# Taking the softmax denominators of one more chunk per tile from pre-added blocks

## The edit

The set of chunks with direct denominators loses the sixth chunk of each query tile. Only the very last chunk of the layer keeps them. All else follows from the list: GpSimd sums the groups 10, 11, 26, 27, 42, 43, 58 and 59 too, TensorE takes these chunks from sums, and VectorE waits for the sum instead of the denominators before it overwrites such a block.

```diff
-        DIRECT = tuple(n for n in range(T * CH) if n % CH in (5,) or n == T * CH - 1)
+        DIRECT = tuple(n for n in range(T * CH) if n == T * CH - 1)
         SUM_GROUPS = [g for g in range(GROUPS) if g // PAIRS not in DIRECT]
```

## The program it belongs to

```python
scores = jnp.einsum('bhnd,bhjcd->bhnjc', q, kc) / jnp.sqrt(jnp.asarray(Dh, dtype=q.dtype))
scores = jnp.clip(scores, -10.0, 10.0)
mask = adj_matrix.reshape(N, Nc, CHUNK)[None, None]
scores = jnp.where(mask == 0, jnp.asarray(-10.0, scores.dtype), scores)
attn = jax.nn.softmax(scores, axis=-1)
ctx = jnp.einsum('bhnjc,bhjcd->bhnd', attn, vc)
...
out = ctx @ Wo.T + bo
out = out + x
```

## Where the time went without the edit

| what | value |
|---|---|
| time, median of 3 runs | 557.73 us (555.8 to 559.07) |
| the profiled execution's own time | 558.88 us |
| its span on the slowest core | 557.1 us |
| spans of the 8 cores | 548.4 to 557.1 us |
| TensorE busy (matmul) | 518.2 us, 93% |
| VectorE busy | 431.9 us, 78% |
| ScalarE busy | 377.2 us, 68% |
| GpSimd busy | 372.8 us, 67% |

### Its profile

The page is one execution under the profiler, slowest core; times in us unless marked ns, Lnnn a source line. Parts: engine busy times, 40 slices in busy tenths (PEclk is TensorE's granted clock), DMA queues, the critical chain, the costliest instruction groups (busy, mean ns, idle before and its releaser), DMA issues.

```text
span 557.1 us, 11333 instructions; the slowest of 8 cores (548.4 to 557.1 us)
## 1 busy us (share of the span) xinstructions
PE 518.2 (93%) x4593; PEld 349.5 (63%) x4593; DVE 431.9 (78%) x651; ACT 377.2 (68%) x439; POOL 372.8 (67%) x247
## 2 busy tenths in 40 slices
PE   7989899999999999999999968739999999999994
PEld 7777534343544344433353317639999999999993
DVE  5976977777787887878869535579989999987844
ACT  3463676676777686776756712469989899899710
POOL 0044675887969989799889861063578969867640
PEclk9989999999999999999999979959999999999998
DMA  7984035554545644544413330140112011200022
GB/s 182 289 185 138 1 80 129 141 128 129 129 115 119 154 118 114 135 131 120 117 41 79 78 78 1 19 97 3 12 28 39 13 28 39 25 16 1 3 76 76
DMA packets 44756, 47.43 MB, mean 85 GB/s; under 512 B 12128, under 2 KB 28320, under 8 KB 44704
## 3 DMA queue, kind: packets, MB, share of 16 engines
q1 hardware_dynamic: 40336, 46.44, 33.4%
q10 hardware_dynamic: 4368, 0.27, 0.6%
HBM read 44.04 MB, written 2.39 MB: 83 GB/s over the span
## 4 chain that ended last, share of the span: by engine, by line
PE 66%; DMA 12%; ACT 9%; DVE 7%; issue 3%; SPq 1%; POOL 1%; DVEq 0%; ACTq 0%; POOLq 0%
PE psA L1543 23%; PE psN L1124 15%; PE psS L1111 14%; ACT ring_s L1415 7%; DMA rb_nrm<-reciprocals 4%; PE psDO L1143 3%; PE psDO L1165 3%; DMA wh<-x 2%; DMA reciprocals<-dr 2%; PE psS L1056 2%; PE psN L1056 2%; DMA xr<-ei_between 2%; DMA dr<-r_f 1%; DVE e_sb L875 1%; PE psDO L1137 1%
## 5 line engine op out<-in xcount | busy, mean ns | idle before, releaser
L1543 PE MATMUL psA<-xy,ring_p 128*128 128x195 bf16 x1024 | 175.7, 249 | 12.0 <-DVE ring_p L1460 10.9
L1543 PE MATMUL psA<-xy,ring_s 128*128 128x195 bf16 x1024 | 175.6, 249 | 0.0
L1415 ACT ACTIVATE ring_s<-eiB,xr 128x1024 int8<-128x1024 f32 x112 | 118.0, 1134 | 0.0
L1543 PEld LDWEIGHTS psA<-xy,ring_p 128*128 128x128 fp8e4 x1024 | 100.4, 98 | 12.8 <-issue 10.6
L875 DVE SCALAR_TENSOR_TENSOR e_hi<-psS,mask 128x1024 f32<-128x1024 f32 x72 | 87.1, 1217 | 18.7 <-PE psS L1111 18.6
L1543 PEld LDWEIGHTS psA<-xy,ring_s 128*128 128x128 fp8e4 x1024 | 100.3, 98 | 0.2
L758 ACT ACTIVATE e_hi<-e_hi 128x1024 f32<-128x1024 f32 x72 | 74.6, 1054 | 33.8 <-DVE e_hi L875 32.8
L526 POOL TENSOR_TENSOR e_sums<-e_hi 128x1024 f32<-128x1024 f32 x30 | 71.9, 2399 | 11.6 <-ACT e_hi L758 11.6
L758 ACT ACTIVATE e_sb<-e_sb 128x1024 f32<-128x1024 f32 x56 | 58.1, 1054 | 31.4 <-DVE e_sb L875 31.0
L875 DVE SCALAR_TENSOR_TENSOR e_sb<-psS,mask 128x1024 f32<-128x1024 f32 x56 | 67.9, 1218 | 14.5 <-PE psS L1111 14.4
L1124 PE MATMUL psN<-e_hi,v_sb 128*32 128x512 f32 x576 | 70.4, 608 | 4.7 <-DVE rb_nrm L826 4.7
(11 more groups left out here) (167 smaller groups left out, 747.9 us busy)
## 6 DMA issues: line engine op xcount, KB each, us to landing
rb_nrm<-reciprocals SPq DMA_DIRECT2D x64, 256.0 KB, 4.2
xr<-adjT SPq DMA_DIRECT2D x24, 512.0 KB, 5.1
eiB<-ei_between SPq DMA_DIRECT2D x7, 512.0 KB, 8.3
wh<-x SPq DMA_DIRECT2D x4, 512.0 KB, 9.4
e_sb<-adjT SPq DMA_DIRECT2D x1, 2048.0 KB, 19.3
rb_nrm<-adjT SPq DMA_DIRECT2D x1, 2048.0 KB, 24.0
xr<-x SPq DMA_DIRECT2D x4, 512.0 KB, 5.1
out<-o_sb SPq DMA_DIRECT2D x4, 512.0 KB, 3.1
```

Of the source, the lines that this page charges most:

```text
L1415: ins = act.activation(ring_s[:, n % RING, k, :], row, ACT.Sign, bias=ejb[:, KC * c + k, hd:hd + 1])
L1543: ins = pe.matmul(psA[:, i % BANKS, br * PARTS * XW:(br + 1) * PARTS * XW], part[:, n % RING, k, tt * TW + j * P:tt * TW + (j + 1) * P], x ...
```

## A guess before measuring

The prediction took TensorE to bound the attention loop (busy 67.5 of the last 68 us tile). Its terms, -0.85 + 2 x 0.6 + 2.3 = about +2.7 us, gave 560.3 us, range 556.5 to 563.5.

## Measured

The kernel now needs 0.77% more time.

| kernel | median | ratio to before, same chip | 95% interval |
|---|---|---|---|
| before, 8 runs | 558.82 us | | |
| changed, 8 runs | 562.31 us | 1.0077 | 1.0049 to 1.0106 |

What follows compares the result with a forecast made beforehand.

Steps and rivals of the forecast that it cites:

- a collision at one chunk: Last tile's sixth chunk: GpSimd's second new sum ends about 306.9, TensorE wants it at 303.69 and stands about 3.1 us.
- The saving: Sixth chunk of each tile: TensorE takes 1.07 us from sums, 1.92 direct; saves 0.85 us a tile, 3.4 in all.
- The last tile's net loss: Last query tile: TensorE's wait of about 3.1 us less the 0.85 us saved, so 2.3 us lost.
- The middle tiles: Two middle tiles: second new sum about 1 us late, a later chunk perhaps 1 us more; 0 to +1 us each.
- the first tile's gain: First query tile: no closing work falls there, so it gains 0.85 us.
- The first term that was left out: TensorE's wait at the last tile's sixth chunk: counted as about 3.1 us of time, with no half clock.
- The second term that was left out: Behind the attention loop: GpSimd has gaps after the last chunk, so nothing more is lost there.
- The way to the other side: Whole kernel: TensorE's waits are absorbed by later slack, only 3.4 us of savings count, 554.3 us; faster by over 0.5% 0.11.
- The load of GpSimd: Experiments' rival, all four sixth chunks: GpSimd's 19 us more work costs each chunk its share wherever it lies; no chance given.

Runs made afterwards that it cites:

- the second profile of the changed kernel: The changed kernel run again unaltered, beside the kernel before on a second chip: ratio 1.0097 (1.0067 to 1.0127), mean core span 556.7 us, +4.8.

## Afterwards

### Why the prediction came out as it did

The prediction was 560.3 us, 2.6 us over the kernel before, range 556.5 to 563.5; measured were 562.31 us and +4.3 us by the ratio. The main cause of the loss is that TensorE stands 3.25 us at one chunk, the sixth of the last tile, until GpSimd has made the second of its two new sums. This was predicted, and the direction with it. The size was short by about 1.7 us. Two terms were put at nothing: TensorE's half clock around the end of this wait, worth 1.2 to 1.4 us, and a longer stretch behind the loop, worth 1.4 us; together they are more than what was short, and the sum doesn't close, as the last points tell. The range was wide enough to hold the result; of the three outcomes the one that came, slower by over 0.5%, had been given a chance of 0.43, a little less than no change with 0.46.

- *The main cause: a collision at one chunk.* Predicted: in the last tile GpSimd has the residual bias and the rest of the closing work between the two new sums, so the second sum comes about 3.1 us after TensorE wants it (the terms of the prediction, 302.14 + 2 x 2.39 - 303.69, give 3.2). The trace shows a wait of 3.25 us there. With direct denominators taken away at this one chunk only, the kernel took 1.0093 times the time before (1.0075 to 1.0110), all the loss; with them taken away at the other three only, 1.0021 (1.0003 to 1.0040). With the residual bias moved behind the loop, the wait fell to 0.94 us and the last tile's loss from 3.6 to 0.2 us. The whole kernel gained less by this (1.0073 times the time before), as the late bias alone costs about 1 us and some more is lost behind the loop, as below.
- *The saving.* Predicted 0.85 us a chunk. The chunk's matmuls took 1.07 us for 1.92, and where TensorE doesn't wait, the step from this chunk's denominators to the next ones shortened from 8.61 to 7.75 us, by 0.86. The last tile's net loss was predicted as 2.3 us. From the denominators of its fifth chunk to those of its last chunk TensorE took 20.7 us before and 23.1 us now in the cores whose clock stayed full, 2.4 us more.
- *The middle tiles.* Predicted: a wait of about 1 us at the sixth chunk and perhaps 1 us at a later one, 0 to +1 us for each tile. Measured: 0.93 us at the sixth chunk of both, 0.89 and 0.56 us at the eighth (in core 1, second and third tile). With the first tile's gain of 0.86 us the three tiles lose 0.7 us in the fastest core, so about 0.8 us for each middle tile.
- *The first term that was left out: the half clock around the end of the wait.* The prediction priced the wait as time only. In 11 of 16 cores of the changed kernel's two profiles, TensorE ran at its 1.2 GHz level for 3.4 us or more, in a stretch that began at most 1.3 us before or after the end of the wait. This costs 1.7 us where it lasts 3.4 us and 2.7 to 2.8 us where it lasts 6.8, in the mean of all cores 1.2 us in one profile and 1.4 us in the other. When the same wait was filled with 13 matmuls whose results are thrown away, the stretch was gone from all eight cores and the mean span of the cores was 0.9 us shorter, standard error 0.4. The Trainium skill says on its page "TensorE: Matmul & The Clock Gate", section "Why this matters for your kernels", that idle gaps between bursts of matmuls put the clock back to half; the traces here agree for the gap of 3.3 us, in 18 of 24 cores (three profiles of kernels with this gap), and show nothing of it where the gap at this place was 0.9 us, in one core 1.15 us (one profile, with the residual bias moved).
- *The second term that was left out: the stretch behind the loop.* The prediction said that nothing more is lost there. From the last chunk's denominators to the last matmul of the layer's output projection TensorE took 22.9 us in the mean of 24 cores (the three profiles in which the first three tiles' sixth chunks were direct, 22.6 to 23.2 us each) and 24.3 us in the mean of 40 cores (the five profiles in which GpSimd summed them, 23.8 to 24.8 us each), standard error of the difference 0.3. In the 32 us behind those denominators the half clock lasted 3.1 us in the first group and 5.0 us in the second, which accounts for about 1.0 of the 1.4 us. Why it lasts longer there, and the other 0.4 us, stay open.
- *The sum of the parts.* In the second profile of the changed kernel 0.7 + 2.4 + 1.4 us are found in the loop and 1.4 us behind it, together 5.9 us, while the mean span of the eight cores grew by 4.8 us on the chip where both kernels were run side by side (standard error 0.4). The surplus may come from the 0.7, which the fastest core alone shows: in the mean over all cores the first three tiles were no slower with sums (230.1 us in 40 cores) than without (230.7 us in 24). With the chunk in the last tile alone the span grew by 5.3 us, of which 24.9 - 20.7 = 4.2 are found in the loop and nothing behind it; that 1.1 us is not found.
- *The way to the other side*, that waits would be absorbed and 3.4 us of savings remain: TensorE takes its work in order and stood 3.25 us at the chunk, and the last tile came out 2.4 us longer, so this wait was not absorbed. The Trainium skill's page "Perfetto Trace Analysis", section "Identifying the Most-Contended Engine", says to optimise the most-contended engine first. By busy time (93%) that was TensorE, though the same section of the Trainium skill warns against judging TensorE's headroom by that measure. Its busy time did fall by 3.2 us, and the kernel became slower: here the share of busy time didn't tell what the edit would do.

The load of GpSimd is not the reason. With the last tile's chunk alone given to it, GpSimd was busy 62.3 us of the last 68 us tile (mean of the cores), hardly more than the 62.1 us before, and yet the whole loss was there. With the other three chunks given to it, it was busy 63.0 us in the same tile, and TensorE lost nothing there: from the fifth chunk to the last it took 20.7 us, as before.

### What to carry to other kernels

When work moves from a full engine to one that is 90% busy, don't ask whether it fits on average: lay it into the receiving engine's program order at the place where it falls, and compare the time at which it ends with the time at which the in-order consumer wants it. Two sums of 2.4 us, which fit in a tile where GpSimd had 6 us of gaps, cost 3.3 us of waiting because the gaps lay elsewhere. And price a wait of TensorE of 3 us above its length: here it brought a half-clock stretch in three cores of four, mostly 1.7 us each. Last, when a part is moved to find a cause, run the kernel before with the same move too: moving the residual bias behind the loop cut the wait from 3.25 to 0.94 us and cost about 1 us by itself.

### What the runs showed of the hardware that was not expected

The clock's answer to a short wait differs from core to core and run to run of one kernel: the same wait of 3.2 to 3.3 us, in the same place, was followed by full speed in 6 of 24 cores, and in the others the granted clock was halved for 3.4 us, in four of them for 6.8. From the last tile's fifth chunk to its last one that gives 23.1, 24.8 or 25.8 us in otherwise equal cores. Since 5, 6 and 7 of the 8 cores had it in the three profiles, a time that is taken on the slowest core will probably hold it nearly always. A matmul of 128x128 by 512 in the float32r type, issued back to back, took 3.30 / 13 = 0.25 us, not the 0.21 us I had assumed.
